# An adaLN attention and expert block on one core: first input rounded straight from PSUM, first values ahead of the first scores, gates and weight pieces at other steps

## The chip, the cores and the metric

The kernel runs on one core of one Trainium2 chip. The metric is the device time of one execution in microseconds (us). Before the change the median of three executions is 1556.0 us (1554.93 to 1557.15).

## What is computed

The input x is 8 sequences of 512 rows of 256 values. Six vectors per sequence (two shifts, two scales, two gates) come from silu(c) times a 256 x 1536 matrix. The first half of the block is attention with 16 heads of 128, causal; the second half is a mixture of six routed experts and two shared ones. Cut to what matters:

```python
mod = (silu(c) @ wmod).reshape(8, 6, 1, 256)
sa, ca, ga, sb, cb, gb = (mod[:, k] for k in range(6))
ga = (2 * (ga >= 0) - 1) * maximum(abs(ga), 0.25)      # gb likewise
h = layernorm(x) * (1 + ca) + sa
x = x + ga * attention(h, W_Q, W_K, W_V, W_O)           # 16 heads, causal softmax
h = layernorm(x) * (1 + cb) + sb
x = x + gb * experts(h, ...)
```

Each product of matrices is done in three passes over operands that are split into a rounded part ("hi", of type fp32r) and the rest ("lo"): hi x hi, lo x hi, hi x lo. So every operand of TensorE is first rounded (mostly on ScalarE) and then subtracted from its full value (on VectorE or GpSimd).

## The kernel before, in words

All work is one list of instructions per engine, written out by hand; the engines meet only in semaphores, and each engine takes its own list strictly in order. SyncE issues every transfer.

**Prologue** (lines 353 to 363, 488 to 493, 627 to 638, 853 to 885, 1188 to 1206). SyncE loads c, the first sequence (`xin`), the first third of the modulation matrix (`wmod[:, :, 0:2D]`), the query and key weights of two heads, the other two thirds of `wmod`, the value weights in four pieces (`wv`, into `stage`) and the remaining query and key weights. VectorE measures and normalises `xin` (L821, L833). TensorE multiplies c into the first shift and scale (L1183, `modulation`), transposes the normalised input into PSUM (L1164), then computes the second shift and scale (L1183) and both gates (L1198). ScalarE takes the transposed input out of PSUM with shift and scale (L602, `ht_evacuate`, to `ht32`) and rounds it in a second instruction (L608, `ht_round`, to `ht_hi`); VectorE and GpSimd subtract one half each (L841, L492, to `ht_lo`). VectorE bounds the gates in five small operations on 8 partitions (L872 to L880, L885).

**Steps.** Then come 8 x 16 steps, one head of one sequence each. In step i TensorE does, in this order (`step`, lines 1272 to 1312): the scores of head i (four row tiles), the queries and keys of head i+1, from the fourth step on the output projection of head i-3, from the third step on the weighted values of head i-2, and in each odd step the values of a pair of heads (`values`, L1262). So a score tile goes a long way before TensorE needs it again as probabilities, two steps later: VectorE masks and finds the maximum (L917), ScalarE takes the exponential (L644), VectorE inverts the sum (L939), GpSimd normalises (L499), VectorE transposes in blocks (L893), SyncE stores the blocks to DRAM and reads them back transposed (L373, L379), ScalarE rounds (L619), GpSimd subtracts (L486). On the way ScalarE and VectorE also take the next queries and keys out of PSUM (L614, L848); the next scores wait for that (`qk_split`).

The values use two PSUM banks (`V_BANK`) that the scores use too, so in an even step two of the four score tiles wait until the values of the step before have been taken out (`v_split`, L1225).

**Extra work of the first 16 steps.** What has no place in the prologue is attached to steps by tables (lines 98 to 100): `WV_AT` and `WO_AT` name the steps in which a piece of the value and of the output weights is rounded on ScalarE (L637) and split on GpSimd (L333; the first value piece on VectorE, L965). SyncE loads a piece of `wo` into the place of a piece of `wv` one step after that piece's `WV_AT` step. `GATES_AT` names four steps at whose end TensorE spreads two sequences' gates over all partitions (`gates_to_all`, L1214, into `V_BANK`) and ScalarE copies them out (L686); two score tiles of the following step wait for that copy (L1229).

```python
98    WV_AT = (0, 1, 3, 4)
99    WO_AT = (2, 5, 6, 7)
100   GATES_AT = (0, 2, 4, 6)
```

## Time and profile before

| | |
|---|---|
| median of three executions | 1556.0 us |
| profiled execution, its own time | 1553.21 us |
| its span, first to last instruction | 1551.2 us |
| TensorE busy | 1516.6 us, 98% of the span |
| GpSimd busy | 1040.3 us |
| VectorE busy | 1034.1 us |
| ScalarE busy | 903.1 us |
| mean granted TensorE clock | 0.994 |

TensorE is busy nearly all the time, so what counts is where it is not, and where it is busy at a lower clock. The span is a time within the device and is 2 us shorter than the execution's own time. Matmuls are pipelined, so the ends of a group are a little later than the start of the next.

### The profile page before, as it was taken

The numbers are of one execution on the slowest core, as the hardware profiler recorded it, in microseconds if no ns is written. First come the engines' busy times: TensorE is split into PE (matmuls) and PEld (weight loads), VectorE is DVE, ScalarE is ACT, GpSimd is POOL, SyncE is SP. The second block draws the span as 40 slices with busy tenths as digits, with TensorE's granted clock in tenths as the row PEclk, the third lists the DMA queues.
The fourth block names the chain that finished last, engine by engine and source line by source line (L and its number), as shares of the span: only waits on it lengthen the run. The fifth ranks groups of instructions, "written<-read, shape, count | busy, mean of one in ns | idle before, by whom it ended". The sixth has DMA issues, their size and how long they took to land.

```text
span 1551.2 us, 27518 instructions
## 1 busy us (share of the span) xinstructions
PE 1516.6 (98%) x9432; PEld 1366.5 (88%) x9432; DVE 1034.1 (67%) x2860; ACT 903.1 (58%) x1914; POOL 1040.3 (67%) x1014
## 2 busy tenths in 40 slices
PE   7899999999999999999999999999999979999998
PEld 5789989999999999998999999989998868888887
...
GB/s 257 161 173 137 185 151 164 137 144 155 166 135 138 150 164 146 143 149 164 137 144 150 169 139 143 157 151 136 150 155 160 155 131 82 95 97 82 83 109 42
DMA packets 172429, 220.58 MB, mean 142 GB/s; under 512 B 12330, under 2 KB 168018, under 8 KB 171906
## 3 DMA queue, kind: packets, MB, share of 16 engines
...
## 4 chain that ended last, share of the span: by engine, by line
PE 85%; DVE 4%; DMA 4%; ACT 3%; issue 1%; POOL 1%; SPq 1%; POOLq 0%; DVEq 0%; ACTq 0%
PE psum L1155 83%; DMA p_dram<-blocks 2%; DMA pt_lo<-p_dram 2%; ACT probs L644 1%; DVE blocks L893 1%; SPq L379 1%; PE psum L1164 1%; ACT pt_hi L619 1%; PE psum L1322 0%; DVE kt_lo L848 0%; PE psum L1316 0%; DMA stage<-in_wo 0%; DVE qt_lo L848 0%; DVE xin L833 0%; DVE z_lo L899 0%
## 5 line engine op out<-in xcount | busy, mean ns | idle before, releaser
L499 POOL TENSOR_SCALAR probs<-probs,inv_sum 128x512 f32<-128x512 f32 (+3 forms) x512 | 264.7, 537 | 265.3 <-DVE inv_sum L939 265.3
L486 POOL TENSOR_TENSOR pt_lo<-pt_lo,pt_hi 128x1280 fp32r<-128x1280 f32 x128 | 379.0, 2961 | 29.4 <-ACT pt_hi L619 28.6
L644 ACT ACTIVATE probs<-probs,neg_max 128x512 f32<-128x512 f32 (+3 forms) x512 | 281.8, 552 | 177.5 <-DVE neg_max L917 177.4
L619 ACT ACTIVATE pt_hi<-pt_lo 128x1280 fp32r<-128x1280 f32 x128 | 163.1, 1274 | 144.7 <-DMA pt_lo<-p_dram 144.5
L893 DVE STREAM_TRANSPOSE blocks<-probs 128x384 f32<-128x384 f32 (+2 forms) x640 | 236.6, 415 | 8.8 <-POOL probs L499 7.9
L917 DVE CUSTOM_DVE_ANT_0 probs<-psum,mask 128x512 f32<-128x512 f32 (+3 forms) x512 | 220.6, 485 | 6.4 <-PE psum L1155 5.7
L1155 PE MATMUL psum<-ht_hi,ws_hi 128*128 128x512 f32 x512 | 202.1, 395 | 0.0
L1155 PE MATMUL psum<-ht_lo,ws_hi 128*128 128x512 f32 x512 | 201.8, 394 | 0.0
L1155 PE MATMUL psum<-ht_hi,ws_lo 128*128 128x512 f32 x512 | 201.5, 394 | 0.0
L899 DVE TENSOR_TENSOR z_lo<-psum,z_hi 128x512 fp32r<-128x512 f32 x128 | 88.4, 691 | 154.3 <-ACT z_hi L625 154.0
L1155 PE MATMUL psum<-kt_hi,qt_hi 128*128 128x512 f32 (+3 forms) x512 | 170.6, 333 | 9.0 <-DVE v_lo L963 4.6
L480 POOL TENSOR_TENSOR ws_lo<-wqk,ws_hi 128x512 fp32r<-128x512 f32 x128 | 165.2, 1291 | 19.5 <-POOL ws_hi L478 4.4
L1155 PE MATMUL psum<-pt_lo,v_hi 128*128 128x512 f32 (+3 forms) x512 | 166.0, 324 | 0.0
L1155 PE MATMUL psum<-pt_hi,v_lo 128*128 128x512 f32 (+3 forms) x512 | 165.7, 324 | 0.0
L1155 PE MATMUL psum<-kt_lo,qt_hi 128*128 128x512 f32 (+3 forms) x512 | 165.5, 323 | 0.0
L1155 PE MATMUL psum<-pt_hi,v_hi 128*128 128x512 f32 (+3 forms) x512 | 165.5, 323 | 0.0
L1155 PE MATMUL psum<-kt_hi,qt_lo 128*128 128x512 f32 (+3 forms) x512 | 165.4, 323 | 0.0
L1155 PE MATMUL psum<-wo_hi,z_hi 128*128 128x256 f32 x512 | 144.0, 281 | 0.1
L1155 PE MATMUL psum<-wo_lo,z_hi 128*128 128x256 f32 x512 | 143.2, 280 | 0.0
L1155 PE MATMUL psum<-wo_hi,z_lo 128*128 128x256 f32 x512 | 142.9, 279 | 0.0
L1155 PE MATMUL psum<-wv_hi,ht_hi 128*128 128x256 f32 x512 | 141.8, 277 | 0.0
L1155 PE MATMUL psum<-wv_lo,ht_hi 128*128 128x256 f32 x512 | 141.3, 276 | 0.0
...
## 6 DMA issues: line engine op xcount, KB each, us to landing
p_dram<-blocks SPq DMA_DIRECT2D x128, 640.0 KB, 3.1
pt_lo<-p_dram SPq DMA_DIRECT2D x512, 160.0 KB, 3.0
...
xin<-in_x SPq DMA_DIRECT2D x8, 512.0 KB, 4.6
xres<-in_x SPq DMA_DIRECT2D x8, 512.0 KB, 5.3
x_dram<-y SPq DMA_DIRECT2D x8, 512.0 KB, 4.3
xin<-x_dram SPq DMA_DIRECT2D x8, 512.0 KB, 4.3
```

Of the source, the lines that this page charges most:

```text
L379: sp.dma_start(pt_lo[two][c * Q:(c + 1) * Q].bitcast(F32).rearrange("p r s q -> p r (s q)"), p_dram[two, c].rearrange("(r i) n -> i r n", ...
L480: pool.tensor_tensor(ws[1][:], src, ws[0][:], ALU.subtract).then_inc(w_staged, 1)
L486: pool.tensor_tensor(flat[1], flat[1].bitcast(F32), flat[0], ALU.subtract).then_inc(pt_split, 1)
L499: pool.tensor_scalar(row, row, inv_sum[:, t:t + 1], 1.0, ALU.mult, ALU.mult).then_inc(p_norm, 1)
L619: act.activation(pt_hi[h % 2][:].rearrange("p r s q -> p (r s q)"), pt_lo[h % 2][:].bitcast(F32).rearrange("p r s q -> p (r s q)"), ACT.Copy)\
L644: act.activation(row, row, ACT.Exp, bias=neg_max[:, t:t + 1], scale=-1.0, accum_out=row_sum[:, t:t + 1]).then_inc(p_exp, 1)
L893: dve.transpose(blocks[:, :, first:first + 3 * (count - 1) + 1:3, :].rearrange("p c j q -> p j c q"), probs[:, at:at + count * P].rearrang ...
L899: dve.tensor_tensor(z[1][:], psum[:, Z_BANK, :], z[0][:], ALU.subtract).then_inc(z_split, 1)
L917: dve.tensor_tensor_reduce(out=probs[:, tile_at(t):tile_at(t + 1)], in0=psum[:, S_BANK[t], S_COL[t]:S_COL[t] + width], in1=mask[:, SEQ - w ...
L1155: last = pe.matmul(out, stationary(s), moving(m), start=start and n == 0, stop=stop and n == len(PASSES) - 1, skip_group_check=skip)
L1164: last = pe.transpose(psum[:, banks[c], t * P:(t + 1) * P], xin[:, t, c * P:(c + 1) * P], ident[:])
```

## The change

The first input is no longer taken out of PSUM to `ht32` and then rounded. ScalarE writes the rounded half-inputs straight from PSUM, while VectorE writes `ht32` from the other PSUM bank; then they change banks. The normalisation signals each of its four tiles, and the transposes follow tile by tile. GpSimd stages the first head's weights only after the normalisation.

The first piece of the value weights is loaded ahead of the rest of `wmod`, rounded at the start of ScalarE's list and split by GpSimd in the prologue. TensorE computes the values of the first pair of heads directly after the first queries and keys, ahead of the first scores, instead of in step 1. ScalarE and VectorE take them out before step 0.

Of the modulation, only the second shift stays in the prologue; the second scale goes to the end of step 0 and the product of the gates to the end of step 1. VectorE's five operations on the gates are spread over steps 1 to 3. The gates are spread over the partitions at steps 4, 6, 10 and 12 instead of 0, 2, 4 and 6, and ScalarE's copy of them comes before its rounding of a weight piece in the same step. The other pieces of `wv` are rounded at steps 2, 5 and 11, those of `wo` at 0, 4, 7 and 13. The first piece of `wo` is loaded in the prologue, when GpSimd has split the first piece of `wv`.

```diff
 GATE_AT, RESIDUAL_AT, STORE_AT = 2, 3, 5
-WV_AT = (0, 1, 3, 4)
-WO_AT = (2, 5, 6, 7)
-GATES_AT = (0, 2, 4, 6)
+WV_AT = (-1, 2, 5, 11)
+WO_AT = (0, 4, 7, 13)
+GATES_AT = (4, 6, 10, 12)
...
 ln_ready = sem("ln_ready")
+ln_tile = sem("ln_tile")
+h_first = sem("h_first")
 ln_psum = sem("ln_psum")
...
     sp.dma_start(wqk[:, 0:2, :], wqk_d[:, 0:2, :]).then_inc(wqk_loaded, DMA_INC)
-    sp.dma_start(wmod[:, :, 2 * D:], wmod_v[:, :, 2 * D:]).then_inc(wmod_rest_loaded, DMA_INC)
     for k in range(CHUNKS):
+        if k == 1:
+            sp.dma_start(wmod[:, :, 2 * D:], wmod_v[:, :, 2 * D:]).then_inc(wmod_rest_loaded, DMA_INC)
         sp.dma_start(stage[:, k * CHUNK:(k + 1) * CHUNK], wv_d[:, k * CHUNK:(k + 1) * CHUNK])\
...
     sp.dma_start(wqk[:, H, :], wqk_d[:, 0, :]).then_inc(wqk_rest_loaded, DMA_INC)
+    sp.wait_ge(wv_split[0], 1)
+    sp.dma_start(stage[:, 0:CHUNK], wo_d[:, 0:CHUNK]).then_inc(wo_loaded[0], DMA_INC)
...
         if first:
-            for k in range(CHUNKS):
+            for k in range(1, CHUNKS):
                 if h == WV_AT[k] + 1:
...
     pool.wait_ge(wqk_loaded, DMA_INC)
+    pool.wait_ge(ln_ready, 1)
     stage_weights(0, 0)
     pool.wait_ge(ht_hi, 1)
+    pool.wait_ge(ht32_ready, DC)
     pool.tensor_tensor(hts[0][1][:, 1, :], ht32[:, 1, :], hts[0][0][:, 1, :], ALU.subtract).then_inc(ht_split, 1)
+    weights_lo(pool, 0, wv_hi, wv_flat, wv_split)
     stage_weights(1, 1)
...
-    act.wait_ge(consts, 5)
-    act.wait_ge(mod_ready, 1)
-    ht_evacuate(0, (ACC_BANK, ACC_BANK + 1), 0, slice(0, 1))
-    ht_round(0, 0)
-    qk_evacuate(0)
-    act.wait_ge(g8, 5)
-    act.activation(gates8_parts[0], gates8, ACT.Copy).then_inc(g8_hi, 1)
     def weights_hi(k, loaded, dst, done):
...
                        ACT.Copy).then_inc(done[k], 1)
+    def v_evacuate(i):
+        for half in range(2):
+            act.wait_ge(v_psum, i + half)
+            act.activation(v[0][:, 2 * half:2 * half + 2, :].rearrange("p t n -> p (t n)"),
+                           psum[:, V_BANK[half], :], ACT.Copy).then_inc(v_hi, 1)
+    act.wait_ge(consts, 5)
+    weights_hi(0, wv_loaded, wv_flat[0], wv_hi)
+    act.wait_ge(mod_ready, 1)
+    act.wait_ge(ln_psum, DC)
+    for c in range(DC):
+        if c:
+            act.wait_ge(ht32_ready, 1)
+        act.activation(hts[0][0][:, c, :], psum[:, ACC_BANK + c, :], ACT.Identity,
+                       bias=mod_t[:, c, 0:1], scale=mod_t[:, DC + c, 0:1])                   .then_inc((h_first, ht_hi)[c], 1)
+    qk_evacuate(0)
+    v_evacuate(1)
...
             z_evacuate(i - 2)
-        if h % 2:
-            for half in range(2):
-                act.wait_ge(v_psum, i + half)
-                act.activation(v[0][:, 2 * half:2 * half + 2, :].rearrange("p t n -> p (t n)"),
-                               psum[:, V_BANK[half], :], ACT.Copy).then_inc(v_hi, 1)
+        if h % 2 and not (first and h == 1):
+            v_evacuate(i)
         if last:
             last_extras(h)
+        if first and h == 3:
+            act.wait_ge(g8, 5)
+            act.activation(gates8_parts[0], gates8, ACT.Copy).then_inc(g8_hi, 1)
         if first:
             for k in range(CHUNKS):
+                if h == GATES_AT[k]:
+                    for m in range(2):
+                        act.wait_ge(gate_psum, 2 * k + m + 1)
+                        act.activation(gates[:, 2 * k + m, :], psum[:, V_BANK[m], :], ACT.Copy)\
+                           .then_inc(gate_copied, 1)
                 if h == WV_AT[k]:
...
                     weights_hi(k, wo_loaded, wo_flat[0], wo_hi)
-                if h == GATES_AT[k]:
-                    for m in range(2):
-                        act.wait_ge(gate_psum, 2 * k + m + 1)
-                        act.activation(gates[:, 2 * k + m, :], psum[:, V_BANK[m], :], ACT.Copy)\
-                           .then_inc(gate_copied, 1)
...
     layer_norm_statistics(0)
-    layer_norm_apply(0)
...
+    dve.wait_ge(ln_rstd, 1)
+    for t in range(NT):
+        dve.tensor_scalar(xin[:, t, :], xin[:, t, :], mv[:, t, 0:1], rstd[:, t:t + 1],
+                          ALU.subtract, ALU.mult).then_inc(ln_tile, 1)
+    dve.wait_ge(ln_tile, NT)
+    dve.sem_inc(ln_ready, 1)
     dve.wait_ge(mod_psum, 1)
     shift_and_scale(0, 0).then_inc(mod_ready, 1)
+    dve.wait_ge(mod_ready, 1)
+    dve.wait_ge(ln_psum, DC)
+    for c in (1, 0):
+        if c == 0:
+            dve.wait_ge(h_first, 1)
+        dve.tensor_scalar(ht32[:, c, :], psum[:, ACC_BANK + c, :], mod_t[:, DC + c, 0:1], mod_t[:, c, 0:1],
+                          ALU.mult, ALU.add).then_inc(ht32_ready, 1)
+    dve.wait_ge(ht32_ready, DC)
     ht_rest(0, 0, 0)
-    dve.wait_ge(mod_psum, 2)
-    shift_and_scale(1, 1).then_inc(mod_ready, 1)
-    dve.wait_ge(mod_psum, 3)
-    dve.tensor_copy(gates8, psum[0:B, 2, :]).then_inc(g8, 1)
-    dve.wait_ge(g8, 1)
-    dve.tensor_scalar(gates8s, gates8, 0.0, 2.0, ALU.is_ge, ALU.mult).then_inc(g8, 1)
-    dve.scalar_tensor_tensor(out=gates8a, in0=gates8, scalar=-1.0, in1=gates8,
-                             op0=ALU.mult, op1=ALU.max).then_inc(g8, 1)
-    dve.wait_ge(g8, 3)
-    dve.tensor_scalar(gates8a, gates8a, GATE_MIN, None, ALU.max).then_inc(g8, 1)
-    dve.wait_ge(g8, 4)
-    dve.scalar_tensor_tensor(out=gates8, in0=gates8s, scalar=-1.0, in1=gates8a,
-                             op0=ALU.add, op1=ALU.mult).then_inc(g8, 1)
     qk_lo(0, 0)
     qk_lo(0, 1)
-    dve.wait_ge(g8_hi, 1)
-    dve.tensor_tensor(gates8_parts[1], gates8, gates8_parts[0], ALU.subtract).then_inc(g8_ready, 1)
+    def v_lo(i):
+        for half in range(2):
+            dve.wait_ge(v_hi, i + half)
+            out = v[1][:, 2 * half:2 * half + 2, :].rearrange("p t n -> p (t n)")
+            hi = v[0][:, 2 * half:2 * half + 2, :].rearrange("p t n -> p (t n)")
+            dve.tensor_tensor(out, psum[:, V_BANK[half], :], hi, ALU.subtract).then_inc(v_split, 1)
+    v_lo(1)
+    def gates_bounded(part):
+        if part == 0:
+            dve.wait_ge(mod_psum, 3)
+            dve.tensor_copy(gates8, psum[0:B, ACC_BANK, :]).then_inc(g8, 1)
+            dve.wait_ge(g8, 1)
+            dve.tensor_scalar(gates8s, gates8, 0.0, 2.0, ALU.is_ge, ALU.mult).then_inc(g8, 1)
+        elif part == 1:
+            dve.scalar_tensor_tensor(out=gates8a, in0=gates8, scalar=-1.0, in1=gates8,
+                                     op0=ALU.mult, op1=ALU.max).then_inc(g8, 1)
+            dve.wait_ge(g8, 3)
+            dve.tensor_scalar(gates8a, gates8a, GATE_MIN, None, ALU.max).then_inc(g8, 1)
+        else:
+            dve.wait_ge(g8, 4)
+            dve.scalar_tensor_tensor(out=gates8, in0=gates8s, scalar=-1.0, in1=gates8a,
+                                     op0=ALU.add, op1=ALU.mult).then_inc(g8, 1)
+    def gates_rest():
+        dve.wait_ge(g8_hi, 1)
+        dve.tensor_tensor(gates8_parts[1], gates8, gates8_parts[0], ALU.subtract).then_inc(g8_ready, 1)
...
             second_apply(1, (0, 1))
+        if first and h == 1:
+            dve.wait_ge(mod_psum, 2)
+            shift_and_scale(1, Z_BANK).then_inc(mod_ready, 1)
+        if first and h == 2:
+            gates_bounded(1)
         dve.wait_ge(p_exp, i * NT + NT)
...
             gate_output(b - 1, b * H)
-        if h % 2:
-            for half in range(2):
-                dve.wait_ge(v_hi, i + half)
-                out = v[1][:, 2 * half:2 * half + 2, :].rearrange("p t n -> p (t n)")
-                hi = v[0][:, 2 * half:2 * half + 2, :].rearrange("p t n -> p (t n)")
-                dve.tensor_tensor(out, psum[:, V_BANK[half], :], hi, ALU.subtract).then_inc(v_split, 1)
-        if first and h == 0:
-            weights_lo(dve, 0, wv_hi, wv_flat, wv_split)
+        if h % 2 and not (first and h == 1):
+            v_lo(i)
+        if first and h == 1:
+            gates_bounded(0)
+        if first and h == 2:
+            gates_bounded(2)
+        if first and h == 3:
+            gates_rest()
...
-    def modulation(first_cols, bank):
-        at = 0
+    def modulation(first_cols, bank, at=0):
         for first_col in first_cols:
...
                 at += B
-        last.then_inc(mod_psum, 1)
-    pe.wait_ge(c_act, 1)
-    pe.wait_ge(wmod_loaded, DMA_INC)
-    modulation((0, D), 0)
-    pe.wait_ge(consts, 5)
-    layer_norm_transposes(0, (ACC_BANK, ACC_BANK + 1))
-    pe.wait_ge(wmod_rest_loaded, DMA_INC)
-    modulation((3 * D, 4 * D), 1)
-    for k in range(2):
-        for c in range(DC):
-            last = pe.matmul(psum[0:B, 2, k * D:(k + 1) * D], act_c[:, c, :],
-                             wmod[:, c, (3 * k + 2) * D:(3 * k + 3) * D],
-                             start=(c == 0), stop=(c == DC - 1))
-    last.then_inc(mod_psum, 1)
-    pe.wait_ge(ht_split, DC)
-    queries_keys(0, 0)
-    pe.wait_ge(mod_ready, 2)
-    pe.wait_ge(g8, 1)
+        return last
+    def values(i, pair, n):
+        for t in range(NT):
+            for c in range(DC):
+                last = split_product(psum[:, V_BANK[t // 2], (t % 2) * 2 * P:(t % 2 + 1) * 2 * P],
+                                     lambda s: hts[n][s][:, c, t * P:(t + 1) * P],
+                                     lambda m: wv[m][:, pair, c, :], c == 0, c == DC - 1)
+            if t % 2:
+                last.then_inc(v_psum, 1)
...
+    pe.wait_ge(c_act, 1)
+    pe.wait_ge(wmod_loaded, DMA_INC)
+    modulation((0, D), 0).then_inc(mod_psum, 1)
+    pe.wait_ge(consts, 5)
+    for t in range(NT):
+        pe.wait_ge(ln_tile, t + 1)
+        for c in range(DC):
+            last = pe.transpose(psum[:, ACC_BANK + c, t * P:(t + 1) * P],
+                                xin[:, t, c * P:(c + 1) * P], ident[:])
+            if t == NT - 1:
+                last.then_inc(ln_psum, 1)
+    pe.wait_ge(wmod_rest_loaded, DMA_INC)
+    modulation((3 * D,), Z_BANK)
+    pe.wait_ge(ht_split, DC)
+    queries_keys(0, 0)
+    pe.wait_ge(mod_ready, 1)
+    pe.wait_ge(wv_split[0], 1)
+    values(1, 0, 0)
+    def gates_product():
+        for k in range(2):
+            for c in range(DC):
+                last = pe.matmul(psum[0:B, ACC_BANK, k * D:(k + 1) * D], act_c[:, c, :],
+                                 wmod[:, c, (3 * k + 2) * D:(3 * k + 3) * D],
+                                 start=(c == 0), stop=(c == DC - 1))
+        last.then_inc(mod_psum, 1)
     def scores(i, h, b, before, first, last):
...
             if t in (2, 1):
-                if h % 2 == 0 and not (first and h == 0):
+                if first and h == 0:
+                    pe.wait_ge(v_split, 1 if t == 2 else 2)
+                elif h % 2 == 0:
                     pe.wait_ge(v_split, before if t == 2 else i)
...
         last.then_inc(o_done, 1)
-    def values(i, pair, n):
-        pe.wait_ge(s_masked, i * NT + NT)
-        for t in range(NT):
-            for c in range(DC):
-                last = split_product(psum[:, V_BANK[t // 2], (t % 2) * 2 * P:(t % 2 + 1) * 2 * P],
-                                     lambda s: hts[n][s][:, c, t * P:(t + 1) * P],
-                                     lambda m: wv[m][:, pair, c, :], c == 0, c == DC - 1)
-            if t % 2:
-                last.then_inc(v_psum, 1)
...
                 pe.wait_ge(acc_gated, b + 1)
+                if first:
+                    pe.wait_ge(g8, 1)
             project(i - 3, (h - 3) % H)
...
                 pe.wait_ge(v_split, i)
+            if first and h == 2:
+                pe.wait_ge(mod_ready, 2)
             weighted_values(i - 2, h % 2)
-        if h % 2:
+        if first and h == 0:
+            modulation((4 * D,), Z_BANK, DC * B).then_inc(mod_psum, 1)
+        if first and h == 1:
+            gates_product()
+        if h % 2 and not (first and h == 1):
             if first and h // 2 % (PAIRS // CHUNKS) == 0:
                 pe.wait_ge(wv_split[h // 2 // (PAIRS // CHUNKS)], 1)
+            pe.wait_ge(s_masked, i * NT + NT)
             values(i, h // 2, n)
...
             pe.wait_ge(s_masked, i * NT + NT)
```

## Rows read from the trace of the kernel before

**Rows 1.** Windows: length, busy PE PEld DVE ACT POOL, clock, DMA share, GB/s.
```profile
0.00:19.20 19.20, 11.36 (x47) 9.51 (x48) 6.83 (x18) 5.04 (x6) 5.79 (x13) 1.00 0.91 363
10.20:60.00 49.80, 42.22 (x192) 33.74 (x193) 31.84 (x83) 28.28 (x60) 27.79 (x30) 0.93 0.64 228
60.00:1000.00 940.00, 938.78 (x5961) 855.09 (x5961) 653.14 (x1878) 581.66 (x1302) 705.37 (x707) 1.00 0.49 150
```

**Rows 2.** What TensorE waited for, 0 to 60 us (total us, times, longest).
```profile
PE psum L1155 <- DVE v_lo L963: 2.2, 1, 2.2
PE psum L1155 <- ACT gates L686: 1.3, 1, 1.3
```

**Rows 3.** Timeline of the prologue: start, length, instruction, idle time before and releaser.
```profile
8.48 2.76 DVE L833 TENSOR_SCALAR xin<-xin,mv,rstd 128x256 f32<-128x256 f32 x4 [1.22 <-POOL rstd L471]
...
11.39 1.94 PE L1164 MATMUL psum<-ident,xin 128*128 128x128 f32 x8 [1.23 <-DVE xin L833]
12.60 1.54 ACT L602 ACTIVATE ht<-psum,mod_t 128x512 f32<-128x512 f32 x2 [9.03 <-PE psum L1164]
...
13.12 3.42 PE L1183 MATMUL psum<-act_c,gates 128*128 128x8 f32 x16
14.18 1.06 ACT L608 ACTIVATE ht_hi<-ht 128x1024 fp32r<-128x1024 f32 x1
...
15.34 1.79 DVE L841 TENSOR_TENSOR ht_lo<-ht,ht_hi 128x512 fp32r<-128x512 f32 x1 [3.93 <-ACT ht_hi L608]
...
16.47 3.23 PE L1198 MATMUL psum<-gates,act_c 128*8 128x256 f32 x8
```

**Rows 4.** Lines L1164 (0 to 20, then 50 to 1500 us) and L833: ns min/median/max.
```profile
L1164 PE MATMUL psum<-ident,xin x8: 421/421/446, 11.4 to 12.9; 128*128 128x128 f32 x8
...
L1164 PE MATMUL psum<-ident,xin x64: 270/272/273, 110.8 to 1179.7; 128*128 128x128 f32 x64
...
L833 DVE TENSOR_SCALAR xin<-xin,mv,rstd x36: 400/409/2518, 8.5 to 1158.1; 128x256 f32<-128x256 f32 x36
```

**Rows 5.** DMA issues of the first 30 us: KB each, median us to landing.
```profile
stage<-in_wv SPq DMA_DIRECT2D x4, 512.0 KB, 9.8
```

**Rows 6.** Chain that ended last, first 140 us: the first queries and keys.
```profile
19.71 2.97 PE psum L1155 x12
```

**Rows 7.** Timeline: first score matmul of steps 0, 1, 3, 4, and of 30, 31, 32.
```profile
24.17 0.47 PE L1155 MATMUL psum<-kt_hi,qt_hi 128*128 128x512 f32 x1 [1.50 <-DVE kt_lo L848]
...
30.84 0.50 PE L1155 MATMUL psum<-kt_hi,qt_hi 128*128 128x512 f32 x1 [0.65 <-DVE kt_lo L848]
...
51.31 0.50 PE L1155 MATMUL psum<-kt_hi,qt_hi 128*128 128x512 f32 x1
...
65.20 0.39 PE L1155 MATMUL psum<-kt_hi,qt_hi 128*128 128x512 f32 x1
...
316.80 0.39 PE L1155 MATMUL psum<-kt_hi,qt_hi 128*128 128x512 f32 x1
...
324.94 0.40 PE L1155 MATMUL psum<-kt_hi,qt_hi 128*128 128x512 f32 x1
...
335.71 0.39 PE L1155 MATMUL psum<-kt_hi,qt_hi 128*128 128x512 f32 x1
```

**Rows 8.** Timeline: the way of head 0's probabilities; the first gates spread; a piece split.
```profile
29.02 1.18 PE L1214 MATMUL psum<-wo_lo,wo_hi 8*128 8x512 f32 x4
...
39.97 1.27 ACT L619 ACTIVATE pt_hi<-pt_lo 128x1280 fp32r<-128x1280 f32 x1 [2.21 <-DMA pt_lo<-p_dram]
...
41.38 2.93 POOL L486 TENSOR_TENSOR pt_lo<-pt_lo,pt_hi 128x1280 fp32r<-128x1280 f32 x1 [0.16 <-ACT pt_hi L619]
...
44.27 2.39 POOL L333 TENSOR_TENSOR wv_lo<-stage,wv_hi 128x1024 fp32r<-128x1024 f32 x1
```

**Rows 9.** Windows, columns as in rows 1: two stretches at half clock.
```profile
43.10:46.50 3.40, 3.40 (x13) 2.98 (x12) 1.91 (x9) 2.46 (x9) 3.40 (x2) 0.50 0.57 154
53.40:56.80 3.40, 3.20 (x11) 3.07 (x12) 1.19 (x7) 1.92 (x6) 2.55 (x2) 0.50 0.55 153
```

## The prediction, made before the changed kernel was run

> **What bounds the kernel now.** I read the stretches first. Behind 60 us TensorE is idle for 940.00 - 938.78 = 1.2 us in 940; between 10.2 and 60 us it is idle for 49.80 - 42.22 = 7.6 us, and its mean granted clock there is 0.93 [rows 1]. The two stretches that make this mean, 3.4 us each at a granted clock of 0.50, that is 1.2 instead of 2.4 GHz, cost 3.4 / 2 = 1.7 us each [rows 9]. So what the opening can give back is about 7.6 + 3.4 = 11 us of 1553, and nothing in the other 1490 us can get faster by this change: its work on TensorE stays the same, only moved.
>
> The list of waits says what the gaps are: two score tiles of step 2 wait 2.2 us for the values to be taken out of PSUM, two of step 3 wait 1.3 us for the copied gates [rows 2]. Each of the two half-clock stretches begins within 1 us behind one of these waits [rows 2, 9]. The timeline of the prologue shows the rest. The transposes start 1.23 us after the modulation ended, because normalising four tiles took 2.76 us, where four take 4 x 0.41 = 1.6 us as a rule of the whole trace [rows 3, 4]; GpSimd was staging weights beside it. Then the input goes through two evacuations (1.54), a rounding (1.06) and a split (1.79), done at 17.1 us, but the first queries and keys start only at 19.7, behind the second modulation and the product of the gates (3.42 and 3.23 us) in TensorE's own list [rows 3, 6].
>
> Step length behind the opening is 324.94 - 316.80 = 8.14 us for an even step and 10.77 for an odd one, so the values of a pair cost 2.6 [rows 7]. Shared out by columns streamed, the 8.14 are scores 1.85, queries and keys 2.95, projection 1.5, weighted values 1.85.
>
> **The clock of the prologue.** The windows give 1.00 for the first 19.2 us [rows 1]. The durations speak against that column: the same transposes take 421 ns there and 272 later [rows 4]. So I take TensorE at 1.2 GHz until about 19 us, where the gates' product ends and the first queries and keys run in 2.97 us [rows 3, 6]. The Trainium skill (TensorE: Matmul & The Clock Gate, Part 1, What's actually happening) says that the low clock is the default state and that activity releases it; the durations agree, the clock column doesn't.
>
> **The change, part by part.**
>
> *Rounding from PSUM.* GpSimd's staging now waits for the normalisation, so the four tiles take 1.6 us and end at 10.1; the modulation ends at 11.39 - 1.23 = 10.16, so the transposes run from 10.2 to 12.1 instead of 11.39 to 13.33 [rows 3, 4]. ScalarE and VectorE then take two turns of 0.77 each, to 13.8 (VectorE's form is not in the trace; I take ScalarE's price). The rounding of 1.06 is gone. The split stays at 1.79, since both engines still do it together: done at 15.6 [rows 3]. Queries and keys can start at 15.7 instead of 19.7, if the second shift (half of 3.42) is through by 13.9. TensorE then idles 1.8 us, where before it had work.
>
> *The first value piece.* ScalarE's list now begins with rounding it, so all of the above waits for its load. A piece landed 9.8 us after its issue [rows 5]. At worst it lands so again, at about 12.8, and costs 1.7 us; at best nothing, as a transfer of 1 MB no longer stands ahead of it. I take 0. GpSimd's split of it (2.39) runs behind the input's split, under the first queries and keys [rows 8]. SyncE waits for that split before it loads the first output piece; nothing else stands in its list until the first blocks.
>
> *First values ahead of the first scores.* Scores of step 0 start at 15.7 + 2.8 + 2.6 = 21.1 at full clock. But the product that ran before the clock rose is gone from here: it began at 16.47, and the next work ran at full clock 3.2 us later [rows 3, 6]. So I let the queries and keys run at half clock for 3 us, which loses 1.5. The ends are 0 (the transposes and the modulation are enough) and 5.4 (all of both products at half clock); the row nearest to it is the product's. Step 0 then starts at 22.6; before, at 24.17 [rows 7].
>
> *Steps 0 to 3.* Head 0's probabilities were split 41.38 + 2.93 - 24.17 = 20.1 us after step 0 began [rows 7, 8]. VectorE now takes the second half of the values out ahead of its first mask, about 0.4 us late, so 20.5. TensorE gets there earlier: 7.0 us for step 0 (6.67 before, plus 0.4; its own work, 4.8 and a quarter of 3.42, is less) and 6.8 for step 1 (4.8 and half of 3.23 at full clock is 6.4, and ScalarE and VectorE need 6.7), then 4.8 in step 2, which makes 18.6 [rows 3, 7]. It waits 1.9 us. With the weighted values step 3 starts 20.5 + 1.9 + 0.2 = 22.6 after step 0, at 45.2 instead of 51.31 [rows 7]. VectorE's work on the gates hides here: ScalarE holds back the exponentials of step 2 anyway, because in its list they stand behind the rounding of head 0's blocks, which waits for the transfer (2.21 us idle before it) [rows 8]. The wait of 2.2 in step 2 is gone.
>
> *Step 3* was 65.20 - 51.31 = 13.9 long [rows 7]. Without its wait and its slow clock it is an odd step of 10.8. I add 0.6, since ScalarE comes to the values late behind a weight piece and the blocks; the ends are 0 and the 2.2 of the old wait [rows 2]. Step 4 then starts at 56.6 instead of 65.2: 8.6 us gained. Not yet done by then are two spreadings of the gates, which moved to steps 10 and 12: 2 x 1.18 = 2.4 [rows 8]. 6.2 are left.
>
> *A slow stretch.* TensorE's new wait of 1.9 us in step 2 lies between the 1.3 and the 2.2 that were followed by half clock [rows 2, 9]. I take one such stretch, 1.7 us; the ends are 0 and 3.4. That leaves 4.5.
>
> *Later steps.* Weight pieces at 4, 5, 7, 11 and 13 and gates at 4, 6, 10 and 12 stay covered: earlier ones sat in steps 4 to 7, and behind 60 us TensorE lost 1.2 us in all [rows 1]. ScalarE now copies the gates ahead of the piece, so the 1.3 should not come back; if it did, four times, it would be 5.2 [rows 2].
>
> **The sum.** The profiled execution took 1553.2 us, 2.8 less than the median of the three runs. 1553.2 - 4.5 = 1548.7 for one like it; against the median, 1556.0 - 4.5 = **1551.5 us**.
>
> **Rivals.**
> 1. *No slow stretch.* For it: between 19.7 and 30.8 there are gaps too, the longest 1.50 us, and no slow stretch followed [rows 7, 9]. Then the gain is 6.2, 1549.8 us; if the clock also rises before the queries and keys, 7.7, 1548.3. The Trainium skill (TensorE: Matmul & The Clock Gate, Why this matters for your kernels) names only idle gaps longer than any that I expect here; by that rule this rival holds, and against it stand the two stretches of this trace. Chance 0.25.
> 2. *A new wait for an old one.* ScalarE's piece and gates in the same step (4, then 7 and 13 with their load issued one step earlier) hold up exponentials or score tiles. For it: the 1.3 us of the gates [rows 2]. Against: the way to the next scores took 6.67 us in step 0, over 1 us less than an even step lasts [rows 7]. Two waits of 1.3 leave 1.9: 1554.1, no difference that can be told. Chance 0.19.
> 3. *The prologue gives nothing.* Queries, keys and values all run at half clock, 3.9 us more than I took: gain 0.6, 1555.4. Chance 0.06.
> 4. *Slower: the low clock stays.* With the dense early product gone and gaps in steps 0 to 2, TensorE stays at 1.2 GHz. From 15.7 us to step 3 it has 2.8 + 2.6 + 3 x 4.8 + 0.9 + 1.6 + 1.9 = 24 us of work. Still low at 42 us, it has done 13 of them, and step 3 starts at 53 instead of 45.2: 4.5 - 7.8 = -3.3, 1559.3 us. It decides from about 41.7 us on. Against it: 3.2 us of product were enough before [rows 3, 6]. Chance 0.08.
>
> The forecast itself (1550 to 1553) has 0.42. About 0.2%, 3.1 us, is what a measurement can tell from no change. Faster: nearly all of the forecast and rival 1, 0.65; the same: rivals 2 and 3 and the forecast's edge, 0.27; slower: 0.08. The range runs from a gain of 8.5 to none, 1547.5 to 1556.0: it takes in rivals 1 to 3 and the bounds of the clock and the waits, but not all mishaps at once.
>
> **What would show it.** Right: transposes end near 12.1, first queries and keys near 15.7 at about half clock for some 3 us, step 0 at 22.6, no wait for the values in step 2 but about 2 us for head 0's split, step 3 near 45, step 4 near 57, steps 10 and 12 longer by 1.2, little idle time behind. Wrong: step 0 not before 24, idle TensorE at steps 4, 7 or 13, or step 3 behind 48.

## The result and the profile after

The changed kernel takes 1553.23 us (median of 20 runs, 1549.2 to 1558.6), the kernel before 1555.96 (20 runs, 1552.9 to 1559.3). The ratio is 0.9982, with a 95% interval of 0.9975 to 0.9990: faster by 2.7 us, where 4.5 were forecast. The profiled execution of the changed kernel is the slowest of its 20 (own time 1558.6 us, span 1556.6), so beside it stands the profile of a second execution of the same kernel, from the first experiment (span 1550.9).

The timeline of the prologue answers to [rows 3]:

```profile
8.47 1.38 DVE L884 TENSOR_SCALAR xin<-xin,mv,rstd 128x256 f32<-128x256 f32 x4 [1.22 <-POOL rstd L476]
...
10.01 1.95 PE L1264 MATMUL psum<-ident,xin 128*128 128x128 f32 x8
...
11.75 1.79 PE L1233 MATMUL psum<-act_c,gates 128*128 128x8 f32 x8
12.05 1.64 ACT L653 ACTIVATE ht_hi<-psum,mod_t 128x512 fp32r<-128x512 f32 x2 [1.86 <-PE psum L1264]
12.07 1.60 DVE L895 TENSOR_SCALAR ht<-psum,mod_t 128x512 f32<-128x512 f32 x2 [1.62 <-PE psum L1264]
13.81 0.69 DVE L859 TENSOR_TENSOR ht_lo<-ht,ht_hi 128x512 fp32r<-128x512 f32 x1
13.82 1.81 POOL L499 TENSOR_TENSOR ht_lo<-ht,ht_hi 128x512 fp32r<-128x512 f32 x1 [1.74 <-ACT ht_hi L653]
...
15.68 0.79 PE L1206 MATMUL psum<-ht_hi,ws_hi 128*128 128x512 f32 x1 [2.14 <-POOL ht_lo L499]
```

Normalising is down from 2.76 us to 1.38, the rounding comes straight from PSUM, and the first queries and keys start at 15.68 instead of 19.71 [rows 6]. The windows answer to [rows 1, 9]; the first two are the queries and keys, and a stretch in step 1:

```profile
15.68:21.40 5.72, 5.72 (x15) 4.56 (x16) 0.69 (x1) 0.79 (x2) 2.40 (x2) 1.00 1.12 481
31.60:35.00 3.40, 3.40 (x13) 3.11 (x12) 2.25 (x10) 1.45 (x5) 3.34 (x2) 0.52 0.52 193
10.20:60.00 49.80, 44.58 (x227) 37.62 (x226) 32.39 (x84) 26.09 (x56) 33.45 (x34) 0.97 0.61 217
60.00:130.00 70.00, 66.47 (x410) 58.80 (x409) 51.36 (x135) 46.03 (x101) 54.52 (x51) 1.00 0.51 155
60.00:1000.00 940.00, 933.28 (x5895) 848.32 (x5893) 649.86 (x1866) 579.67 (x1302) 701.26 (x699) 1.00 0.49 150
```

The first row's clock of 1.00 is not to be believed: the twelve matmuls of the queries and keys follow each other at 0.427 us there, later ones of the same shape at 0.23. Between 10.2 and 60 us TensorE is idle 5.2 us instead of 7.6, but behind 60 us it is idle 6.7 instead of 1.2, of which 3.5 lie in the 70 us up to 130. What it waited for there, first from 0 to 60 us and then from 60 to 130 (total, times, longest), answers to [rows 2]; the 6.6 us for the first weights, the same before, are left out:

```profile
PE psum L1206 <- DVE kt_lo L866: 3.0, 3, 1.2
PE psum L1206 <- POOL ht_lo L499: 2.1, 1, 2.1
...
PE psum L1206 <- DVE v_lo L907: 2.4, 2, 1.2
PE psum L1206 <- ACT gates L698: 1.0, 1, 1.0
```

The waits for the values and the gates in [rows 2] are gone from steps 2 and 3; waits for the same two kinds of data stand in steps 4, 6 (values) and 7 (gates) instead, 3.4 us in all. The starts of the scores of steps 0, 1, 3, 4 and 8 answer to [rows 7], first in the second execution of the changed kernel, then of steps 0, 3, 4 and 8 in the profiled one:

```profile
22.77 0.39 PE L1206 MATMUL psum<-kt_hi,qt_hi 128*128 128x512 f32 x1
29.75 0.50 PE L1206 MATMUL psum<-kt_hi,qt_hi 128*128 128x512 f32 x1 [1.23 <-DVE kt_lo L866]
46.37 0.50 PE L1206 MATMUL psum<-kt_hi,qt_hi 128*128 128x512 f32 x1 [1.14 <-DVE kt_lo L866]
57.25 0.48 PE L1206 MATMUL psum<-kt_hi,qt_hi 128*128 128x512 f32 x1
101.59 0.39 PE L1206 MATMUL psum<-kt_hi,qt_hi 128*128 128x512 f32 x1
```

```profile
24.03 0.40 PE L1206 MATMUL psum<-kt_hi,qt_hi 128*128 128x512 f32 x1
47.58 0.50 PE L1206 MATMUL psum<-kt_hi,qt_hi 128*128 128x512 f32 x1 [1.14 <-DVE kt_lo L866]
59.27 0.50 PE L1206 MATMUL psum<-kt_hi,qt_hi 128*128 128x512 f32 x1 [0.67 <-DVE kt_lo L866]
104.12 0.39 PE L1206 MATMUL psum<-kt_hi,qt_hi 128*128 128x512 f32 x1
```

The lead is by how much earlier a step starts than in the profile of the kernel before. At step 4 it is 65.20 - 57.25 = 8.0 us in the one and 5.9 in the other. At step 8, which started at 105.97 before, 4.4 and 1.9 of it are left; at step 16 (182.84 before; 180.69 and 183.24 after) 2.2 and -0.4. The profile of the kernel before is 2.8 us under that kernel's median, and the second execution is at its own median. So only 0.3 us of lead is left at the end of the second execution: of its 2.2 us at step 16, all but 0.2 go in steps 18 (9.31 us, 8.83 before) and 24 (10.44, 8.97 before). The steps of one profile each do not add up to the 2.7 us of the medians.

Steps 4 to 7 hold the first loss: 44.3 and 44.9 us, where they took 40.8 before. VectorE and GpSimd of the profiled execution show a likely reason:

```profile
41.16 2.97 POOL L491 TENSOR_TENSOR pt_lo<-pt_lo,pt_hi 128x1280 fp32r<-128x1280 f32 x1 [0.76 <-ACT pt_hi L627]
...
42.47 2.20 DVE L919 SCALAR_TENSOR_TENSOR y<-xres 8x512 f32<-8x512 f32 x1
...
50.23 2.98 POOL L491 TENSOR_TENSOR pt_lo<-pt_lo,pt_hi 128x1280 fp32r<-128x1280 f32 x1 [0.79 <-ACT pt_hi L627]
...
51.21 2.53 DVE L925 SCALAR_TENSOR_TENSOR xres<-y 8x512 f32<-8x512 f32 x1
...
61.08 2.95 POOL L491 TENSOR_TENSOR pt_lo<-pt_lo,pt_hi 128x1280 fp32r<-128x1280 f32 x1
...
61.91 2.66 DVE L931 TENSOR_TENSOR wo_lo<-xres,wo_lo 8x512 fp32r<-8x512 f32 x1
...
64.50 0.67 DVE L963 CUSTOM_DVE_ANT_0 probs<-psum,mask 128x512 f32<-128x512 f32 x1
```

Each of the three gate operations (8x512) ends 0.54 us behind the GpSimd split that it began beside (44.67 and 44.13; 53.74 and 53.21; 64.57 and 64.03), so it lasts as long as that split has left. In VectorE's list the first mask of step 4 stands behind the last of them and starts 64.50 - 59.27 = 5.2 us behind its scores, normally 1.1 to 1.4.

The kernel before has the same twice in its prologue, where it could have been read:

```profile
15.31 1.27 POOL L492 TENSOR_TENSOR ht_lo<-ht,ht_hi 128x512 fp32r<-128x512 f32 x1 [4.54 <-ACT ht_hi L608]
...
23.55 1.28 POOL L480 TENSOR_TENSOR ws_lo<-wqk,ws_hi 128x512 fp32r<-128x512 f32 x1
...
23.94 1.44 DVE L885 TENSOR_TENSOR wo_lo<-xres,wo_lo 8x512 fp32r<-8x512 f32 x1
```

The last gate operation ended 0.55 us behind the split of the weights (25.38 and 24.83), and L841 of [rows 3] as much behind L492 (17.13 and 16.58): it took 1.79 us for the half-input that took VectorE 0.69 after the change, where GpSimd's half took the 1.81.

### The profile page after: what moved, and what is told of

Read it like the earlier page. It is cut to its first block, busy times and chain, and to the rows that moved or that the text cites. A ratio compares the mean times of both kernels' runs of the same rounds, so it can differ in the third digit from the quotient of the medians.

```text
span 1556.6 us, 27524 instructions
## 1 busy us (share of the span) xinstructions
PE 1518.4 (98%) x9432; PEld 1367.9 (88%) x9432; DVE 1035.9 (67%) x2861; ACT 901.9 (58%) x1913; POOL 1043.8 (67%) x1015
## 4 chain that ended last, share of the span: by engine, by line
PE 83%; DVE 5%; DMA 5%; ACT 3%; issue 1%; POOL 1%; SPq 1%; POOLq 0%; DVEq 0%; ACTq 0%
PE psum L1206 81%; DMA p_dram<-blocks 2%; DMA pt_lo<-p_dram 2%; ACT probs L662 2%; DVE blocks L939 1%; SPq L384 1%; ACT pt_hi L627 1%; DVE kt_lo L866 0%; PE psum L1392 0%; PE psum L1215 0%; DVE qt_lo L866 0%; PE psum L1386 0%; DVE v_lo L907 0%; DVE z_lo L945 0%; POOL pt_lo L491 0%
## 5 line engine op out<-in xcount | busy, mean ns | idle before, releaser
L485 POOL TENSOR_TENSOR ws_lo<-wqk,ws_hi 128x512 fp32r<-128x512 f32 x128 | 165.2, 1291 | 19.2 <-POOL ws_hi L483 4.5
```

The costliest lines, as they stand in the source:

```text
L485: pool.tensor_tensor(ws[1][:], src, ws[0][:], ALU.subtract).then_inc(w_staged, 1)
```

## The experiments

My theory 1 for the first four runs: the gate operations wait for GpSimd and hold VectorE, and this makes steps 4 to 7 late. Rivals: it is the weight pieces, which sit in steps that are full already, or the clock, which rises late (theory 2). When both repairs had shortened these steps (e2, e3), theory 1 became that gates and pieces each hold up steps 4 to 7 by themselves. All times compare with the kernel before on the same chip: 1555.31 us for the first four runs, 1556.17 for the next four, 1555.48 for the last four. The table shows each run's median and ratio, and from its one profile the start of step 0, the time from there to step 3, the length of steps 4 to 7, and the half-clock stretches (3.4 us each, 1.7 lost) between 25 and 60 us.

| run | us | ratio, 95% | step 0 | to step 3 | steps 4-7 | stretches |
|---|---|---|---|---|---|---|
| before | 1555.96 | 1 | 24.17 | 27.14 | 40.77 | 2 |
| after | 1553.23 | 0.9982 (0.9975-0.9990) | 24.03 | 23.55 | 44.85 | 1 |
| e1_same | 1552.98 | 0.9987 (0.9977-0.9997) | 22.77 | 23.60 | 44.34 | 0 |
| e2_gates_psum | 1550.19 | 0.9964 (0.9952-0.9977) | 23.20 | 24.21 | 41.55 | 0 |
| e3_pieces_later | 1551.86 | 0.9980 (0.9969-0.9991) | 23.94 | 23.64 | 42.02 | 1 |
| e4_fill | 1554.42 | 0.9991 (0.9982-1.0000) | 23.08 | 23.52 | 44.09 | 0 |
| e5_both | 1551.69 | 0.9972 (0.9962-0.9982) | 23.69 | 24.39 | 40.42 | 2 |
| e6_values_late | 1552.01 | 0.9976 (0.9964-0.9988) | 22.51 | 26.11 | 41.53 | 0 |
| e7_old_input | 1551.73 | 0.9971 (0.9959-0.9984) | 23.26 | 24.25 | 42.18 | 0 |
| e9_product_early | 1554.12 | 0.9987 (0.9976-0.9998) | 26.15 | 24.32 | 40.42 | 1 |
| e14_gates_no_sbuf | 1550.72 | 0.9959 (0.9944-0.9975) | 23.80 | 22.66 | 42.00 | 1 |
| e10_and_pieces | 1549.36 | 0.9958 (0.9940-0.9975) | 24.09 | 22.62 | 42.80 | 1 |
| e11_up_in_parts | 1550.31 | 0.9971 (0.9957-0.9985) | 22.97 | 22.34 | 41.62 | 0 |
| e12_fill | 1547.67 | 0.9941 (0.9921-0.9961) | 23.71 | 22.57 | 41.56 | 0 |

**e1_same**: the changed kernel, nothing edited.

> The changed kernel again, nothing altered, so that its profile can be told from the slowest of its executions, which is the one shown first. Every theory expects about 1553 us, 0.998 of the kernel before. Theory 1 (VectorE's gate operations with two inputs in SBUF are held up by GpSimd): the operations of lines 919, 925 and 931 take 2 to 2.7 us again where 0.7 would do, the first mask of step 3 comes 5 us or more after the step's first score matmul, and steps 4 to 7 last more than 43 us together. Theory 2 (the clock rises late): full speed some 5 to 6 us after the first queries and keys start.

Steps 4 to 7 are as long again, 44.34 us, without any half-clock stretch: the loss there belongs to the kernel, not to one execution. Step 3's first mask starts 5.3 us behind its scores. Full speed came 3.2 us after the first queries and keys started, not 5 to 6.

**e2_gates_psum**: the gates' arithmetic takes the raw product from PSUM, so that no operation has two inputs in SBUF; ScalarE's copy of them and VectorE's last subtraction move from step 3 to step 2.

```diff
-dve.scalar_tensor_tensor(out=gates8a, in0=gates8, scalar=-1.0, in1=gates8, ...)
+dve.scalar_tensor_tensor(out=gates8a, in0=raw8, scalar=-1.0, in1=gates8, ...)
...
-dve.scalar_tensor_tensor(out=gates8, in0=gates8s, scalar=-1.0, in1=gates8a, ...)
+dve.scalar_tensor_tensor(out=raw8, in0=raw8, scalar=0.0, in1=gates8a, op0=ALU.is_ge, op1=ALU.mult)
+dve.scalar_tensor_tensor(out=raw8, in0=raw8, scalar=2.0, in1=gates8a, op0=ALU.mult, op1=ALU.subtract)
...
-dve.tensor_tensor(gates8_parts[1], gates8, gates8_parts[0], ALU.subtract)
+dve.tensor_tensor(gates8_parts[1], raw8, gates8_parts[0], ALU.subtract)
```

> The gates are bounded with at most one input from SBUF per operation, the other from PSUM; the same result. Theory 1: no operation on the gates takes over 0.8 us, the first mask of step 3 comes about 3 us earlier, steps 4 to 7 take about 41 us together instead of 45, and the kernel gains 2 to 4 us on the changed one, about 1550. Rival (the weight pieces at steps 4, 5 and 7 are what delays these steps): under 1 us gained, steps 4 to 7 still at 44 to 45.

2.8 us less than e1_same, and steps 4 to 7 are 2.8 shorter: theory 1 holds for the gates' work, though the edit changes its form and its place at once, and no run separates the two. Steps 6 and 7 take 9.33 and 10.86 us (10.80 and 11.64 in e1_same), step 4 still 10.50 (10.81). Its timeline of GpSimd's split of head 0 and of VectorE shows one operation that still goes from SBUF to SBUF, the floor (the maximum with 0.25), and two of those that don't:

```profile
40.31 2.93 POOL L491 TENSOR_TENSOR pt_lo<-pt_lo,pt_hi 128x1280 fp32r<-128x1280 f32 x1 [1.51 <-ACT pt_hi L627]
...
40.74 2.78 DVE L923 TENSOR_SCALAR y<-y 8x512 f32<-8x512 f32 x1
43.55 0.69 DVE L925 SCALAR_TENSOR_TENSOR psum<-psum,y 8x512 f32<-8x512 f32 x1
...
48.85 0.66 DVE L934 TENSOR_TENSOR wo_lo<-psum,wo_lo 8x512 fp32r<-8x512 f32 x1
```

The operation that took 2.66 us (L931 above) now takes 0.66, beside GpSimd's splits of weights and of head 1; L925 began when head 0's split was over, and e14 below has such operations beside it. The floor, 0.41 us alone, takes 2.78 and ends 0.28 us behind the split (43.52 and 43.24). The Trainium skill (SBUF — State Buffer, Who interferes with whom) says that a VectorE instruction with two inputs in SBUF contends with a GpSimd instruction that reads SBUF, and that copies and tensor-scalar operations can; by it the other gets the shared port only when the first is done. The end times of these rows agree.

**e3_pieces_later**: only the weight pieces move.

```diff
-WV_AT = (-1, 2, 5, 11)
-WO_AT = (0, 4, 7, 13)
+WV_AT = (-1, 2, 7, 11)
+WO_AT = (0, 5, 9, 13)
```

> The second output piece one step later (5 instead of 4), the third value piece two steps later (7 instead of 5), the third output piece two steps later (9 instead of 7); all else as in the changed kernel. Theory 1: no difference beyond 1 us. Rival (weight pieces delay steps 4 to 7): steps 4 to 7 take 41 to 42 us together, 2 to 4 us gained.

Steps 4 to 7 are 2.3 us shorter in the profile, again in steps 6 and 7 (9.50 and 10.86); step 4 stays at 10.81. In these steps that is what the rival expected. The median is 1.1 lower, which the intervals do not separate. So either edit alone frees steps 6 and 7: it takes both the late VectorE and the piece to be late there.

**e4_fill**: five matmuls, whose result nobody reads, keep TensorE at work ahead of the first queries and keys.

```diff
+pe.wait_ge(w_staged, 1)
+pe.wait_ge(wv_hi[0], 1)
+for _ in range(5):
+    pe.matmul(psum[:, V_BANK[0], :], ws[0][:, 0, 0, :], wv_flat[0][:, 0:512], start=True, stop=True)
 pe.wait_ge(ht_split, DC)
```

> Five extra matmuls of 512 columns on weights that are already there, in the gap ahead of the first queries and keys; their result is overwritten. Theory 2 (only dense products raise the clock, and the gap delays that): full speed about 2 us earlier, step 0 starts about 1 us earlier (23.0 instead of 24.0), 0.5 to 1 us gained in all. Rival (the rise comes at a time that the products before do not move): step 0 at 24.0, no gain.

No gain: the queries and keys began 1.0 us later (16.73), and the clock rose at 18.4 us, where e1_same had 18.9 without them. One execution of each cannot show whether the matmuls did that.

**e5_both**: e2 and e3 together.

> The gates' work on VectorE reads PSUM (as in the second run) and the weight pieces sit at steps 2, 7, 11 and 5, 9, 13 (as in the third). Theory 1 (the two are separate causes that both hold up steps 4 to 7: VectorE's long gate operations, and ScalarE's piece in a step that already has work): steps 4 to 7 together take 40.4 to 41.0 us (41.55 with the gates alone repaired, 42.0 with the pieces alone moved, 40.4 being the two even and two odd steps with the gates' 1.2 in two of them), time about 1549.6 us, ratio to before 0.9958 to 0.9965. Rival (the pieces only hurt because the long gate operations had made the steps late): steps 4 to 7 stay at 41.5 and the time is that of the gates alone, 1550.2, ratio 0.9964.

Steps 4 to 7 take 40.42 as theory 1 has it, step 4 9.35 at last, but the ratio is no lower than e2's. The windows (columns as in [rows 1]) show half-clock stretches in steps 1 and 3; step 3 took 12.4 us for it, and gave the others time to catch up, so the 40.42 need not be the edit's.

```profile
31.20:34.60 3.40, 3.40 (x13) 3.12 (x12) 2.15 (x9) 1.25 (x3) 3.30 (x2) 0.51 0.52 193
48.20:51.60 3.40, 3.40 (x12) 3.11 (x13) 3.04 (x8) 2.86 (x5) 3.25 (x3) 0.50 0.54 199
```

The next three undo one part of the change each, on e5_both. **e6_values_late** puts the first values back into step 1:

```diff
 queries_keys(0, 0)
...
-values(1, 0, 0)
...
-if h % 2 and not (first and h == 1):
+if h % 2:
```

> As e5_both, but the values of the first pair go back from ahead of the first scores to step 1, with ScalarE's and VectorE's evacuation of them. Theory (the prediction's: the early values are what removes the wait of 2.2 us in step 2): step 0 starts 2.6 to 3.9 us earlier (19.5 to 20.5), step 1 is 2.6 longer, step 2 waits about 2 us for the values again, step 3 starts 1 to 2 us later than in e5_both and the time is 1 to 2 us longer, 1551. Rival (head 0's chain, from the first scores to the split of its probabilities some 20.5 us later, sets step 3, and TensorE only waits for it at another place): the chain starts 2.6 to 3.9 us earlier, so step 3 starts 1 to 3 us earlier than in e5_both and the time is 1 to 3 us shorter, 1547 to 1548.5.

Neither: 0.3 us slower, not to be told from nothing. Step 0 came only 1.2 us earlier (the queries and keys ran at half clock to 20.7, in e5_both to 20.9), steps 0 to 2 took 1.7 longer, and a wait of 1.3 us for the values was back in step 2.

**e7_old_input** rounds the first input from SBUF again, and VectorE no longer writes `ht32`:

```diff
-act.activation(hts[0][0][:, c, :], psum[:, ACC_BANK + c, :], ACT.Identity, ...)
+ht_evacuate(0, (ACC_BANK, ACC_BANK + 1), 0, slice(0, 1))
+ht_round(0, 0)
...
```

> As e5_both, but the first input goes back to two evacuations on ScalarE, a rounding and then the split, instead of being rounded straight from PSUM. Theory (the prediction's: the rounding of 1.06 us lies on the path to the first queries and keys): these start near 16.8 instead of 15.7, step 0 and all behind it about 1 us later, time 1 us longer. Rival (TensorE is at half clock there and the clock rises at its own time, so that a later start runs more of the queries and keys at full clock): step 0 moves by less than 0.5 us and the time by nothing that can be told.

Its timeline:

```profile
11.86 1.45 ACT L610 ACTIVATE ht<-psum,mod_t 128x512 f32<-128x512 f32 x2 [1.27 <-PE psum L1253]
...
13.33 1.06 ACT L616 ACTIVATE ht_hi<-ht 128x1024 fp32r<-128x1024 f32 x1
...
16.33 0.79 PE L1195 MATMUL psum<-ht_hi,ws_hi 128*128 128x512 f32 x1 [2.42 <-DVE ht_lo L855]
```

The queries and keys start 0.6 us later than in e5_both, step 0 starts 0.4 earlier (the clock rose at 19.2 us, not 20.9), and the time is the same: the rival.

**e9_product_early** puts the second modulation and the product of the gates back ahead of the queries and keys:

```diff
-modulation((3 * D,), Z_BANK)
+modulation((3 * D, 4 * D), Z_BANK).then_inc(mod_psum, 1)
 pe.wait_ge(ht_split, DC)
+gates_product()
 queries_keys(0, 0)
...
```

> As e5_both, but the second modulation and the product of the gates go back ahead of the first queries and keys. Theory (the prediction's: dense work ahead of them gives back the full clock, so that they lose nothing): the queries and keys start at 18.9 to 19.0, run in 2.8 to 3.0 us throughout at full clock, step 0 starts near 24.3, 1 to 1.5 us later than in e5_both, steps 0 and 1 are 0 to 0.8 shorter, no half-clock stretch follows in step 1, and the time is within 1 us of e5_both, on the longer side. Rival (the moved product is worth its whole length): step 0 and step 3 start 3 us later than in e5_both and the time is 3 us longer.

```profile
14.66 1.85 PE L1234 MATMUL psum<-act_c,gates 128*128 128x8 f32 x8
16.44 3.58 PE L1274 MATMUL psum<-gates,act_c 128*8 128x256 f32 x8
19.96 0.80 PE L1207 MATMUL psum<-ht_hi,ws_hi 128*128 128x512 f32 x1
20.55 0.63 PE L1207 MATMUL psum<-ht_lo,ws_hi 128*128 128x512 f32 x1
20.98 0.53 PE L1207 MATMUL psum<-ht_hi,ws_lo 128*128 128x512 f32 x1
21.34 0.39 PE L1207 MATMUL psum<-ht_hi,ws_hi 128*128 128x512 f32 x1
```

Nearest the rival: step 0 starts 2.5 us later and the time is 2.4 longer (the intervals of the ratios overlap by 0.0006). The full clock did not come before the queries and keys, dense as the product ahead of them was; it came at 21.3 us, in the middle of the queries and keys (lengths from 0.63 to 0.39).

**e14_gates_no_sbuf**: e2 with the floor taken from PSUM too.

```diff
-dve.tensor_copy(gates8, raw8)
...
-dve.tensor_scalar(gates8a, gates8a, GATE_MIN, None, ALU.max)
+dve.tensor_scalar(gates8a, raw8, -1.0, GATE_MIN, ALU.mult, ALU.max)
+dve.scalar_tensor_tensor(out=gates8a, in0=raw8, scalar=GATE_MIN, in1=gates8a, op0=ALU.max, op1=ALU.max)
```

> The changed kernel with the gates' work on VectorE rewritten so that every operation of it reads PSUM, the floor included (in the second run the floor still went from SBUF to SBUF and took 2.78 us, ending 0.28 us behind GpSimd's split of head 0); weight pieces as in the change. Theory (VectorE's SBUF-to-SBUF operations wait for GpSimd's to end, wherever they stand): every gate operation takes 0.65 to 0.70 us, step 2 is 8.3 to 8.8 us long instead of 10.45, with TensorE's wait for head 0's split of about 2 us left in it, step 3 starts 22 to 22.6 us after step 0 (24.2 in the second run; 22.6 was the prediction's), and the time is about 1.5 us below the second run's 1550.2: 1548.5 to 1549, ratio 0.995 to 0.9958. Rival (step 2 is as long as it is because of head 0's chain and the exponentials behind its rounding, as the prediction had it, and the floor's 2.8 us lie beside that): step 2 stays at 10 us or more and the time at 1550, ratio 0.9964.

Every operation takes 0.64 to 0.69 us, and step 3 starts when the theory had it. Step 2 is even shorter, 7.40 us, as a half-clock stretch in step 1 had used up its wait. The time settles nothing: the ratio, 0.9959, stands between the theory's 0.995 to 0.9958 and the rival's 0.9964, and its interval takes in both. Rows of GpSimd, VectorE, ScalarE and of the scores of step 3:

```profile
40.91 2.98 POOL L491 TENSOR_TENSOR pt_lo<-pt_lo,pt_hi 128x1280 fp32r<-128x1280 f32 x1 [0.51 <-ACT pt_hi L627]
...
42.51 0.68 DVE L923 SCALAR_TENSOR_TENSOR psum<-psum,y 8x512 f32<-8x512 f32 x1
43.23 0.69 DVE L926 SCALAR_TENSOR_TENSOR psum<-psum,y 8x512 f32<-8x512 f32 x1
...
46.46 0.50 PE L1205 MATMUL psum<-kt_hi,qt_hi 128*128 128x512 f32 x1 [0.26 <-DVE kt_lo L866]
...
47.68 1.27 ACT L627 ACTIVATE pt_hi<-pt_lo 128x1280 fp32r<-128x1280 f32 x1 [2.84 <-DMA pt_lo<-p_dram]
...
49.47 0.69 DVE L946 TENSOR_TENSOR z_lo<-psum,z_hi 128x512 fp32r<-128x512 f32 x1 [2.06 <-ACT z_hi L633]
```

L923 begins and ends inside GpSimd's split of head 0 (to 43.89) and takes 0.68. Step 3 starts 22.66 us after step 0. But then ScalarE is idle 2.84 us for head 1's blocks to come back from memory, VectorE behind it 2.06, and step 3's first mask starts 4.2 us behind its scores. Head 1's scores began at 30.79 and its reload landed 16.9 us later; steps 1 and 2 took only 15.7. So TensorE waits again for part of what it gained: steps 4 to 7 take 42.00 us, where e2 had 41.55.

**e10_and_pieces**: e14 with the pieces of e3.

> As e14_gates_no_sbuf, with the weight pieces at steps 2, 7, 11 and 5, 9, 13 besides. Theory 1 (the pieces hold up steps 4 to 7 by themselves): steps 4 to 7 take 40.4 us, about 1.1 less than in e14_gates_no_sbuf, and the time is 1 us shorter, 1547.5 to 1548. Rival (what they gave the whole run of both could not be told from nothing): 40.4 in these steps, but the time equal to e14_gates_no_sbuf within 0.5 us, as something later takes it back.

Theory 1 (its second form) falls for the pieces: steps 4 to 7 take 42.8 us, not 40.4, with 11.7 in step 4, whose delay begins in step 3 (whose first mask starts 4.5 us behind its scores; 4.2 in e14); steps 5 to 7 are as in e14. The median is 1.4 lower, within the intervals. With the gates repaired the pieces cost nothing that shows; the 40.42 of e5 and e9 followed a step 3 of 12.4 us.

**e11_up_in_parts**: e10, and the up weights' load leaves the end of the first batch.

```diff
-    sp.dma_start(stage[:, 0:up_d.shape[1]], up_d).then_inc(up_loaded, DMA_INC)
+if b == 1 and 2 <= h < 9:
+    at = slice((h - 2) * 2 * D, (h - 1) * 2 * D)
+    sp.dma_start(stage[:, at], up_d[:, at]).then_inc(up_loaded, DMA_INC)
...
```

> As e10_and_pieces, and the load of the up weights (1.8 MB, ahead of step 16's store on the same queues) is issued in seven parts in the second batch's steps 2 to 8. Theory (steps 16 to 18 lose 0.4 to 3.6 us by execution because that load stands ahead of step 16's blocks): step 16's reloads start 11.1 us after its scores instead of 12.8 to 13.0, step 18 is 8.14 to 8.2 us long, and the time is about 1.2 us shorter than e10_and_pieces, 1546.5. Rival (it moves to steps 18 to 24, or the loss has another cause): no step from 18 to 24 is shorter in sum, and the time is that of e10_and_pieces within 0.5.

Step 16's reloads start 11.1 us after its scores (12.9 in e10) and step 18 takes 8.14 (9.33), as expected; step 24 takes 10.4 (9.95), and the median is not lower. Step 24 goes by execution: 10.44 in e1, and 9.03 in e12, which loads the up weights in the same parts. So step 18 is 1.2 us shorter, but these runs can't tell whether the time is.

**e12_fill**: e11 with 13 matmuls that nobody reads, where TensorE waits in steps 0 and 2.

```diff
+for _ in range(count):
+    pe.matmul(psum[:, ACC_BANK + 1, P:], wv_flat[0][:, 0:P], hts[0][0][:, 0, 0:SEQ - P], start=True, stop=True)
...
```

> As e11_up_in_parts, with 6 matmuls of 384 columns whose result nobody reads behind step 0's work and 7 ahead of step 2's weighted values, where TensorE waits 1.2 and about 1.5 to 2 us. Theory (the half-clock stretches of the opening, which some executions have and some have not, follow such waits): no stretch at half clock between 25 and 60 us, nor in the median run, so the time is 0.5 to 1.5 us shorter than e11_up_in_parts and its runs lie closer together. Rival (the stretches come by execution whatever TensorE does there, or the dummies cost what they save): time equal to e11_up_in_parts or up to 0.5 us longer, spread as before.

The fastest version, 0.9941 of the kernel before and 2.6 us under e11 (the two intervals overlap by 0.0004). Neither profile has a half-clock stretch in the opening, and e12's starts step 16 later than e11's (177.75 and 176.88). So it is not shown that the fill earns the difference, nor how.

## Why the prediction was right in sign and too high in size

- **Rounding from PSUM.** The times came as forecast: transposes done at 12.0 (12.1), queries and keys at 15.68 (15.7). But the cause of the 4 us was not the rounding: undone, it costs 0.6 us of start and no time (e7). The order of TensorE's list makes the difference: with the product and half the modulation ahead, the queries and keys start at 19.96 and the time is 2.4 us longer (e9).
- **The first value piece** cost nothing, as taken: nothing waited for it. The rest of `wmod`, now loaded behind it, came 0.9 us late for the second shift in e1, but the queries and keys started at 15.69 all the same.
- **First values ahead of the first scores.** The wait in step 2 went, as forecast, and came back with the undo (1.3 us, e6). That this earned time is not shown: undone, it costs 0.3 us, within the intervals.
- **The clock.** The queries and keys (in the profiled execution the first values too) ran at half clock for 3.2 us (e1) to 5.7 (the profiled execution), a loss of 1.6 to 2.9 where I took 1.5. My reason is not borne out: the clock rose at 21.3 us with the product ahead (e9), later than without it in e1 (18.9).
- **Steps 0 to 3.** Forecast 22.6 us; 23.6 measured. The step that failed is "VectorE's work on the gates hides here": its operations wait for GpSimd's splits. With that work off SBUF the 22.6 is there (22.3 to 22.7 in e10, e11, e12 and e14). The wait for head 0's split, forecast as 1.9, was 1.6 us in e1 and e11, 0.5 in e12, and none in the profiled execution, where a half-clock stretch in step 1 took its place.
- **Step 3.** 10.9 us in e1 and 11.7 in the profiled execution, 11.4 forecast.
- **A slow stretch.** One was forecast behind step 2's wait. (Of the two in the kernel before, the second began at 53.4, 0.2 us before its wait ended, not behind it.) 13 profiles of the changed kernel and its variants have 7 between 25 and 60 us, most of them in step 1: 0.5 on average, not 1. The Trainium skill (TensorE: Matmul & The Clock Gate, Why this matters for your kernels) gives long idle gaps between bursts of matmuls as what brings the clock down. The waits ahead of the seven stretches lasted 1.2 to 1.9 us, shorter than its gaps, and speak against taking that as the only cause.
- **Later steps at nothing.** This is the term that made the gain too high. In e1, 8.0 us of lead at step 4 became 2.2 at step 16, where 4.5 were forecast. Of the 5.8 lost, 2.2 go in steps 8 to 15, nearly all for the gates of steps 10 and 12 (2.4 forecast), and 44.34 - 40.77 = 3.6 in steps 4 to 7, which I had set at 0, inside the bound of 5.2. Of these 3.6, 1.9 are in steps 6 and 7 and come from the gates' operations and the pieces together: either repair brings the two steps back (e2, e3). Step 5 has 0.2. The other 1.5 are in step 4, and stay with both repaired (10.8 us in e1, 11.7 in e10). The rows of e14 point to head 1's blocks, which come back too late for such a lead; no run moves them, so that part of the cause stays open. e1's profile had no stretch to pay (1.7), so the sum missed by less than this term.
- **The rivals.** The nearest is the second, a new wait for an old one (1554.1): it has the place and nearly the price, and one of the signs named for being wrong came, idle TensorE at steps 4 and 7 (1.2 and 0.5 us in e1). But its cause was half seen: it put the delay on ScalarE's pieces and gates, where VectorE was held by GpSimd, and with the gates repaired the pieces do no harm that shows (e2, e10). The low clock never stayed: it was up by 21.7 us in every profile.
